# First loads over two queues, expert weights loaded in two later parts, and layer-norm work spread over the turns

### What does this kernel compute?

```python
h = x + attn(layernorm(x), ctx, ctx, Wq, Wk, Wv, Wo, bq, bk, bv, bo)
t = layernorm(h)                                   # 2048 tokens
shared = sum_s gelu(t @ shared_up[s].T) @ shared_down[s].T
probs  = softmax(t @ router_w.T);  top_p, top_i = top_k(probs, 4)
gate   = zeros.at[top_i].add(top_p)
routed = sum_r (gelu(t @ routed_up[r].T) * gate[:, r]) @ routed_down[r].T
out = h + shared + routed
```

### What does the change do?

- SyncE's queue issues `x` part 0, the identity, `wq`, `bq` and the other parts of `x`, then the nine constants. ScalarE's queue issues `wk`, `ctx` 0, `bk` and `ctx` 1. Of the six DMAs of the first operands (batch 0, half 0) three go over ScalarE's queue.
- `ctx` has three buffers in place of two, and is loaded one turn ahead.
- The expert weights have buffers of their own (before, they lay in `probs`). The up weights are loaded at the end of turn 2 and the down weights at the end of turn 4; they are split in thirds in turns 3 to 8.
- Parts 3 and 4 of `x` get their statistics, normalisation and transposes in turns 2 and 3; parts 2 to 4 are normalised by ScalarE, with a shift that VectorE works out.
- `bo` is added to `x` by batch, one batch (two tiles) in each turn, and not by four tiles in turn 2.
- The bias product and its addition move from the end of turn 0 to turn 1, and the memsets are shared out otherwise; `zeros_1` writes half as many elements, as f32.
- TensorE does matmuls on a zeroed tile (10 at the start, 2 in turn 0, 10 at its end) whose result nobody reads.
- The steps of batch 7 (and one of batch 6) come some units later, in one more turn, which also holds one more early chunk.

```diff
-    LAST_LAG = 4
+    LAST_LAG = 5
...
-        early_units = ((8, 10), (1, 2, 4, 6, 8, 10), (0, 1, 2, 4, 6, 7, 8, 9, 10))
+        early_units = ((8, 10), (1, 2, 4, 6, 8, 10), (0, 1, 2, 4, 6, 7, 8, 9, 10), (0,))
...
-        xn_units = {(0, 9): 1, (1, 4): 2, (1, 7): 3, (1, 10): 4}
+        xn_units = {(0, 9): 1, (1, 4): 2, (2, 8): 3, (3, 8): 4}
+        act_xn_units = {(1, 1): 2, (2, 5): 3, (3, 5): 4}
+        late_x = {2: 3, 3: 4}
...
+        w_units = {(3 + n, 7): (which, n % 3) for n, which in enumerate(("up",) * 3 + ("dn",) * 3)}
...
@@ sync
-            for dst, src in ((wq_sb, wq_t), (wk_sb, wk_t), (bq_sb, bq), (bk_sb, bk)):
+            for dst, src in ((wq_sb, wq_t), (bq_sb, bq)):
                 sp.dma_start(dst[:, :], src).then_inc(w_in, 16)
+            for q in range(1, len(X_PARTS)):
+                load_x(q)
...
+                    if (c, half) == (0, 0) and n % 2 == 1:
+                        continue
                     sp.dma_start(qk_op[side][pair_rows[n], heads, :, :], qk[rows, a:b + 1:b - a, :]).then_inc(op_in[half], 16)
...
-                    for q in range(2, len(X_PARTS)):
-                        load_x(q)
-                    for dst, src in ((up_f[:, 0:P], sup_t), ..., (spr_b[:, :, :], spread)):
-                        sp.dma_start(dst, src).then_inc(ff_in, 16)
...
+                if turn.at == 2:
+                    for dst, src in ((up_f[:, 0:P], sup_t), (up_f[:, P:NCH * P], rup_t)):
+                        sp.dma_start(dst, src).then_inc(up_in, 16)
+                if turn.at == 4:
...
@@ gpsimd
-                    if isinstance(turn.at, int) and turn.at == 2 and t % 3 == 2:
-                        add_bo(t // 3)
+                    if t == 2 and turn.batch(2) is not None:
+                        add_bo(turn.batch(2))
+                    if (turn.at, t) in w_units:
+                        which, n = w_units[turn.at, t]
+                        pool.wait_ge(w_hi, w_order[turn.at, t])
+                        lo_part(...).then_inc(w_lo, 1)
...
-                    pool.wait_ge(w_hi, 1)
-                    lo_part(up_l, up_f, up_h).then_inc(w_lo, 1)
-                if turn.at == 1:
-                    pool.wait_ge(w_hi, 2)
-                    lo_part(dn_l, dn_f, dn_h).then_inc(w_lo, 1)
...
@@ scalar
+            act.dma_start(wk_sb[:, :], wk_t).then_inc(w_in, 16)
+            act.dma_start(ctx[0][:, :], ctx_t[:, 0:S]).then_inc(ctx0_in, 16)
+            act.dma_start(bk_sb[:, :], bk).then_inc(w_in, 16)
+            act.dma_start(ctx[1][:, :], ctx_t[:, S:2 * S]).then_inc(ctx1_in, 16)
...
-                    if isinstance(turn.at, int) and (turn.at, t) == (0, 9):
-                        zeros_1(1)
+                    if (turn.at, t) == (0, 10):
+                        operands_0()
...
+                    if (turn.at, t) in act_xn_units:
+                        q = act_xn_units[turn.at, t]
+                        act.wait_ge(shift1, q - 1)
+                        for a in range(*X_PARTS[q]):
+                            nc.scalar.activation(xn[:, a, :], x2[:, a, :], ACT.Identity, bias=nmr1[:, a:a + 1],
+                                                 scale=rs1[:, a:a + 1]).then_inc(xn_done, 1)
...
-                if turn.at == 0:
-                    act.wait_ge(ff_in, 16 * 5)
-                    nc.scalar.copy(up_h[:, :], up_f).then_inc(w_hi, 1)
-                    nc.scalar.copy(dn_h[:, :], dn_f).then_inc(w_hi, 1)
...
@@ vector
-                        for q in range(2, len(X_PARTS)):
-                            stats_1(q)
+                    if t == 1 and turn.at in late_x:
+                        stats_1(late_x[turn.at])
...
+                    if (turn.at, t) == (0, UNITS - 1):
+                        dve.wait_ge(c_in, 16 * 9)
+                        nc.vector.tensor_copy(bv_all[:, :], ...).then_inc(bv_spread, 1)
+                        stats_1(2)
...
-                    if isinstance(turn.at, int) and turn.at == 1 and t in (3, 6):
-                        apply_1(2 + t // 3)
...
@@ tensor
+            def warm_up(n):
+                for _ in range(n):
+                    mm(psum[:, BANK_M + 2, :], warm[:, 0:P], warm[:, :], start=True, stop=True)
...
+                    if (turn.at, t) == (0, 8):
+                        warm_up(2)
...
                 if turn.at == 0:
-                    pe.wait_ge(c_in, 16 * 9)
-                    pe.wait_ge(bv_spread, 1)
-                    mm(psum[:, BANK_B, 0:E], bv_all[:, :], wo_sb[:, :], start=True, stop=True).then_inc(bv_ps, 1)
-                    pe.wait_ge(bo_done, 1)
+                    warm_up(10)
...
+            pe.wait_ge(warm_set, 1)
+            warm_up(10)
             pe.wait_ge(id_in, 16)
```

More of the change, by code:

```diff
@@ L136, in xattn_moe_kernel @@
         halfs = sb("halfs", [P, NTT], F32)
-        ctx2 = [sb(f"ctx{s}", [E, S], F32) for s in range(2)]
+        nmr1 = sb("nmr1", [P, NTT], F32)
+        ctx = [sb(f"ctx{n}", [E, S], F32) for n in range(3)]
         qk2 = [sb(f"qk{s}", [P, 6, S], BF16) for s in range(2)]
@@ L148, in xattn_moe_kernel @@
         probs = [sb(f"probs{g}", [P, J * S + J * P], F32) for g in range(G)]
-        up_f, dn_f = probs[2][:, 0:NCH * P], probs[3][:, 0:NCH * E]
+        up_f, dn_f = sb("up_f", [E, NCH * P], F32), sb("dn_f", [P, NCH * E], F32)
+        warm = sb("warm", [P, BANK], BF16)
         o_raw = sb("o_raw", [P, G, S], F32)
@@ L289, in projection, with xn_bank @@
             return turn if t == unit and turn.batch(0) is not None else None
-        xn_units = {(0, 9): 1, (1, 4): 2, (1, 7): 3, (1, 10): 4}
+        xn_units = {(0, 9): 1, (1, 4): 2, (2, 8): 3, (3, 8): 4}
+        act_xn_units = {(1, 1): 2, (2, 5): 3, (3, 5): 4}
+        late_x = {2: 3, 3: 4}
+        def xn_bank(q):
+            return BANK_PV - q % 2 if q < 3 else BANK_A
+        WTHIRD = NCH // 3 * P
+        w_units = {(3 + n, 7): (which, n % 3) for n, which in enumerate(("up",) * 3 + ("dn",) * 3)}
+        w_order = {at: n + 1 for n, at in enumerate(w_units)}
         steps = {
@@ L310, in xattn_moe_kernel @@
             ("router", 6): (10, 5), ("top", 6): (10, 6), ("xl", 6): (10, 4), ("exp", 6): (10, 7), ("is_top", 6): (10, 7),
[L311 to L314, removed]
+            ("chosen", 6): (11, 2), ("gate", 6): (11, 2), ("g_parts", 6): (11, 3), ("gates", 6): (11, 8),
+            ("recip", 7): (10, 1), ("rden", 7): (10, 5), ("o", 7): (10, 7), ("rstd2", 7): (11, 1), ("norm2", 7): (11, 1),
+            ("xn2", 7): (11, 3), ("xl", 7): (11, 4), ("router", 7): (11, 5), ("top", 7): (11, 6), ("is_top", 7): (11, 6),
+            ("exp", 7): (11, 6), ("chosen", 7): (11, 10), ("gate", 7): (11, 10), ("g_parts", 7): (11, 10), ("gates", 7): (12, 0),
         }
@@ L349, in load_x, with load_ctx @@
                 sp.dma_start(x2[:, tiles, :], x_v[:, tiles, :]).then_inc(x_in[q], 16)
-            def load_ctx(c, side, done):
-                start = c * S
-                sp.dma_start(ctx2[side][:, :], ctx_t[:, bass.ds(start, S)]).then_inc(done, 16)
+            def load_ctx(c):
+                sp.wait_ge(v_ps, count(c - 2))
+                sp.dma_start(ctx[c % 3][:, :], ctx_t[:, S * c:S * c + S]).then_inc(ctx_in, 16)
             load_x(0)
             sp.dma_start(id_f[:, :], ident).then_inc(id_in, 16)
-            for dst, src in ((wq_sb, wq_t), (wk_sb, wk_t), (bq_sb, bq), (bk_sb, bk)):
+            for dst, src in ((wq_sb, wq_t), (bq_sb, bq)):
                 sp.dma_start(dst[:, :], src).then_inc(w_in, 16)
+            for q in range(1, len(X_PARTS)):
+                load_x(q)
             def operands(c, side, half):
@@ L380, in turn_of @@
                 c = turn.batch(0)
-                if c is not None and not (isinstance(c, int) and c < 2):
-                    sp.wait_ge(v_ps, count(c - 1))
-                    load_ctx(c, turn.side(0), ctx_in)
                 if isinstance(c, int) and c == 0:
-                    load_ctx(0, 0, ctx_in)
-                    load_x(1)
-                    load_ctx(1, 1, ctx1_in)
                     sp.wait_ge(hrow_zero, 1)
@@ L418, in turn_of @@
                     operands(c, turn.side(0), 0)
+                    if 2 <= c + 1 < NB:
+                        load_ctx(c + 1)
                 c = turn.batch(1)
@@ L421, in turn_of @@
                     maxima(c, turn.side(1), 0)
+                if turn.at == 2:
+                    for dst, src in ((up_f[:, 0:P], sup_t), (up_f[:, P:NCH * P], rup_t)):
+                        sp.dma_start(dst, src).then_inc(up_in, 16)
+                if turn.at == 4:
+                    for dst, src in ((dn_f[:, 0:E], sdown), (dn_f[:, E:NCH * E].rearrange("p (c h) -> p c h", h=E), rdown),
+                                     (spr_b[:, :, :], spread)):
+                        sp.dma_start(dst, src).then_inc(dn_in, 16)
             attention(sp, turn_of)
@@ L433, in _ @@
         def _(pool):
+            nc.gpsimd.memset(warm[:, :], 0.0).then_inc(warm_set, 1)
             nc.gpsimd.memset(zero[:, :], 0.0).then_inc(zero_set, 1)
```

(99 more changed lines are left out.)

31 lines of the change are left out of this document (12 added, 19 removed).

### What did one profiled run look like?

One profiled execution on the slowest core, in us unless ns is written; L12 is line 12 of the kernel. 1 busy time (PEld: TensorE's weight loads), 2 busy tenths in 40 slices (PEclk: granted clock), 3 DMA queues, 4 the chain that ended last, 5 costly groups with the idle time before them and its releaser, 6 DMA issues.

```text
span 216.7 us, 5060 instructions
## 1 busy us (share of the span) xinstructions
PE 185.3 (86%) x1546; PEld 135.4 (62%) x1546; DVE 167.2 (77%) x610; ACT 144.2 (67%) x277; POOL 111.2 (51%) x213
## 2 busy tenths in 40 slices
PE   0650878966999999999999998899986999999992
PEld 0330556654667777777777674477864888787870
DVE  5559798852688999999999896159967497787781
ACT  8373423854776878778787868877655477668551
POOL 8529652695465866858668667623645700000000
PEclk9999997997899999999999999999999699999999
DMA  3487413023133232232322300100000010010011
GB/s 77 98 233 252 107 28 100 2 80 84 43 80 99 63 103 73 77 101 67 105 67 78 82 29 3 33 27 5 3 0 0 2 50 0 3 48 0 13 36 48
DMA packets 23737, 12.99 MB, mean 60 GB/s; under 512 B 4696, under 2 KB 23400, under 8 KB 23712
## 3 DMA queue, kind: packets, MB, share of 16 engines
q1 hardware_dynamic: 23616, 12.65, 21.3%
q0 software_dynamic: 96, 0.03, 0.1%
HBM read 3.86 MB, written 1.05 MB: 23 GB/s over the span
## 4 chain that ended last, share of the span: by engine, by line
PE 51%; DVE 15%; POOL 9%; issue 9%; SPq 8%; DMA 3%; ACT 3%; DVEq 0%; POOLq 0%; ACTq 0%
PE psum L1006 5%; PE psum L988 4%; PE psum L968 4%; SPq L372 4%; DVE sb_masked L815 3%; PE psum L930 3%; PE psum L927 3%; PE psum L928 3%; PE psum L911 3%; PE psum L912 3%; PE psum L910 3%; POOL sb_probs L462 3%; PE psum L919 3%; POOL sb_ex L529 3%; DMA sb_x<-in_x 2%
## 5 line engine op out<-in xcount | busy, mean ns | idle before, releaser
L626 ACT ACTIVATE sb_probs<-psum 128x512 f32<-128x512 f32 x96 | 54.3, 603 | 7.9 <-PE psum L988 6.6
L462 POOL TENSOR_SCALAR_AFFINE_SELECT sb_probs<-sb_probs 128x256 f32<-128x256 f32 (+1 forms) x96 | 45.2, 488 | 18.7 <-ACT sb_probs L626 17.8
L815 DVE CUSTOM_DVE_ANT_0 sb_masked<-psum,sb_fut_w 128x256 bf16<-128x256 f32 x128 | 47.4, 418 | 4.7 <-PE psum L968 4.6
L570 ACT ACTIVATE sb_probs<-psum 128x512 f32<-128x512 f32 x36 | 21.6, 600 | 18.1 <-PE psum L912 18.0
L968 PE MATMUL psum<-sb_qk_op 96*128 96x256 bf16 x128 | 26.1, 290 | 8.4 <-issue 6.4
L712 DVE TENSOR_TENSOR sb_probs<-sb_probs,psum 128x512 f32<-128x512 f32 x32 | 21.9, 683 | 9.8 <-ACT sb_probs L570 9.8
L821 DVE TENSOR_REDUCE sb_mx<-psum 128x4 f32<-128x512 f32 x32 | 21.6, 675 | 7.8 <-PE psum L974 7.6
L988 PE MATMUL psum<-sb_qk_op 128*128 128x256 bf16 x128 | 24.9, 277 | 1.0 <-ACT sb_probs L626 0.7
L719 DVE TENSOR_TENSOR sb_hid_l<-sb_probs,sb_hid_h 128x512 fp32r<-128x512 f32 x36 | 24.7, 685 | 0.2
L576 ACT CAST sb_hid_h<-sb_probs 128x512 fp32r<-128x512 f32 x36 | 22.1, 614 | 2.7 <-DVE sb_probs L712 2.7
L1006 PE MATMUL psum<-sb_probs,sb_v_op 128*32 128x256 f32 x256 | 20.9, 398 | 1.9 <-POOL sb_probs L462 1.0
(11 more groups left out here) (116 smaller groups left out, 415.1 us busy)
## 6 DMA issues: line engine op xcount, KB each, us to landing
sb_qk_op<-sb_qk SPq DMA_DIRECT2D x96, 64.0 KB
sb_ctx<-in_ctx_t SPq DMA_DIRECT2D x8, 128.0 KB, 2.3
sb_num<-sb_o_raw SPq DMA_DIRECT2D x8, 128.0 KB, 2.1
out<-sb_o_raw SPq DMA_DIRECT2D x4, 256.0 KB, 2.3
sb_x<-in_x SPq DMA_DIRECT2D x3, 256.0 KB, 5.7
sb_probs<-in_rup_t SPq DMA_DIRECT2D x1, 512.0 KB, 5.8
sb_probs<-in_rdown SPq DMA_DIRECT2D x1, 512.0 KB, 6.2
sb_x<-in_x SPq DMA_DIRECT2D x2, 128.0 KB, 2.4
```

The source lines that it names most:

```text
L462: nc.gpsimd.affine_select(out=v, in_=v, compare_op=ALU.is_ge, fill=0.0, base=0, pattern=[[0, v.shape[1]], [1, P]], channel_multiplier=-1). ...
L570: nc.scalar.activation(gel[buf[k]], psum[:, k % UP_BANKS, :], ACT.Gelu).then_inc(u_gelu, 1)
L626: nc.scalar.activation(probs[g][:, u * BANK:(u + 1) * BANK], psum[:, BANK_S + n % SB, :], ACT.Exp, scale=float(DH) ** -0.5).then_inc(s_exp, 1)
L815: nc.vector.tensor_tensor_reduce(masked[:, 2 * (t % 4) + n, :], psum[:, BANK_M + t % MB, S * n:S * n + S], fut_w[:, :], -1.0, 3.0e38, ALU. ...
```

### How long did it take before?

| | before |
|---|---|
| time, median of 3 (lowest to highest) | 217.01 us (214.48 to 219.2) |
| profiled execution, own time / span | 218.47 us / 216.7 us |
| mean granted TensorE clock | 0.974 |
| busy, TensorE / VectorE / ScalarE / GpSimd | 185.3 / 167.2 / 144.2 / 111.2 us |
| TensorE busy in 0 to 15, 15 to 30, 30 to 45, 45 to 60 us | 5.06, 8.35, 12.28, 12.43 us |
| longest waits of TensorE | 6.6 us for the first `ctx`, 6.4 us ahead of the first maxima |

### Faster or slower?

Run time went up by 1.5%.

| | before | after |
|---|---|---|
| time, median of 3 (lowest to highest) | 217.01 us (214.48 to 219.2) | 219.65 us (219.28 to 219.82) |
| ratio to before, 95% interval | | 1.0152 [1.0097, 1.0207] |
| profiled execution, own time / span | 218.47 / 216.7 us | 219.65 / 217.9 us |
| mean granted TensorE clock | 0.974 | 0.942 |

The kernel is 1.5% slower, where 208.0 us had been forecast. From the page after: the busy line, TensorE's row of the 40 slices and the granted clock of each slice.

The account below looks back on a forecast made before the run. TensorE (VectorE beside it) bounds the middle; waits through DMAs, VectorE and GpSimd bound the first 55 us. Gains of 5.5, 1.5 and 3.5 make 10.5 us, less 1.5: 217.0 - 9 = 208.0 us, between 202.5 and 213.0.

Parts of the forecast that it names:

- 1.5 given back: After turn 3's projections: weight splits and normalisations in full turns, expert loads in SyncE's queue and last-turn waits cost 1.5 us.
- First operands: Start of the kernel: with expert loads gone and three DMAs on ScalarE's queue, TensorE starts near 17 us, 5.5 us gained.
- Turn 1: VectorE's normalisations leave the chain and idle matmuls bring TensorE to its pace earlier: about 1.5 us gained.
- Turn 2: GpSimd's bias additions, 5.0 us of the chain's first 60 us, become 0.6 us a turn: 3.5 us counted as gained.
- From there the work is the same: From the projections of turn 3 on, the 10.5 us gain should reach the end, less 1.5 us taken back.
- The strongest other way: GpSimd's splits and the loads stretch turns 3 to 8 by 1.5 us each: about 217 us; within 2% had chance 0.11.
- The end: Last turns: later places of batch 7's steps may save a little, no size given; waits in the extra turn counted as cost.

### Why was the prediction wrong?

The forecast was 208.0 us, with 10.5 us gained by the projections of turn 3 and 1.5 given back; measured were 219.65 us against 217.01.

**The main cause.** The change is slower because parts 3 and 4 of `x` were moved into turns 2 and 3 as a hand-over over three engines in units close together: reciprocal root on GpSimd (1.05 us, behind a bias addition, the low part of q and k and a mask), shift on VectorE, four normalisations on ScalarE (1.65 us). Every engine runs its stream in order, so in each of the two turns VectorE stood up to 2.3 us, ScalarE 2.4 us and TensorE 2.5 and 2.6 us, and TensorE's granted clock, 1.00 before the first stop, was 0.52 in 40 to 46 us. With only the places of these instructions changed, the kernel took 213.61 us, and with the parts back in turn 1, 212.43 us: 7.2 us less than the changed kernel, 0.9866 [0.982, 0.9913] of before. Both kept a granted clock of 1.00 from 34 us on; how much of the 6 to 7 us is the stops and how much the clock was not parted. The Trainium skill ("TensorE: Matmul & The Clock Gate", section "HAM oscillation — how this bites in real kernels") tells of a matmul kernel in which TensorE falls back to the lower clock in its waits for DMAs and pays for it in every tile. The trace shows the same behind waits for other engines, with a granted clock of 0.52 behind one stop and 0.72 behind the other; but the kernel before had stretches at 0.50 in this part too (36 to 38 and 52 to 54 us), so against it the stops weigh more than the clock.

**First operands: right.** They were to start near 17 us and not 22.60, for 5.5 us; they started at 17.87, for 4.7 us. The queue of SyncE was free of the expert loads, and half of the first DMAs went over ScalarE's. The Trainium skill ("DMA: Bandwidth & Descriptors", section "Issuing engines are not separate DMA queues") says that a second issuing engine saves only the time of issuing; that fits here, where these issues had taken 0.7 us each, but no run here parted that share from the loads taken out.

**Turn 1: near in size, wrong in one reason.** 1.5 us had been expected from VectorE's normalisations leaving and from idle matmuls bringing TensorE to its pace; it came to 2.1 us. At the start of GpSimd's low part of q and k in turn 2 (an instruction once a turn, whose starts give the lengths of turns here) the changed kernel was 6.8 us ahead, against a forecast of 7.0: the first operands fell short by 0.8 us and turn 1 gave 0.6 more, so the closeness is in part luck. 1.9 us of the lead came from having parts 3 and 4 out of turn 1, and was paid back in turns 2 and 3. The pace was misread as well: 0.85 us for a pair of f32 matmuls was only its piece of the chain, and the timeline has that pair at 1.06 us, in a stretch at the lower clock. And the idle matmuls had no part in the time: without them the kernel took 219.46 us and was 0.4 us later at that instruction.

**Turn 2: the step that failed.** The forecast took the 5.0 us of bias additions off GpSimd's part of the chain, counted 3.5 us of it as gained, and noted the full ScalarE and GpSimd without following what was put in the place of the additions: the hand-over was a term put at nothing there. Turn 2 became 2.6 us longer (19.0 against 16.4), and the additions took 0.73 us a turn where 0.6 had been taken. With the parts of `x` out of it, turn 2 took 13.6 us, 2.8 us less than before, so the gain of 3.5 was nearly there to be had.

**"From there the work is the same": also wrong.** Turn 3 holds part 4's hand-over and the first split, and took 18.6 us against 13.2. The 1.5 us given back for splits, normalisations and loads was mis-sized: turns 3 to 6 alone lost 8.2 us. The strongest other way, splits and loads stretching turns 3 to 8 by 1.5 us each to about 217 us, had the better total but not the cause. Turns 4 to 6 lost 0.9 us each; with the expert and `ctx` loads moved in SyncE's order they lost 0.3 each, the splits staying where they were, but the whole kernel still took 219.55 us, as turn 1, which now held the loads, grew by 1.4 us. With the `ctx` loads alone moved (and the parts of `x` in turn 1) the three turns gained 0.5 us in all, so the expert loads seem to be the larger part, which no run shows by itself. What is left there, and 1.8 us of turn 3, stays open; the splits and the bias additions were not tried by themselves.

**The end: a small gain foreseen only vaguely.** That batch 7's later places "may as well save a little" was worth 2.5 us: with the old places the changed kernel took 222.11 us. This hid part of the loss.

### What carries over to other kernels?

Before moving work into a stage that has room on average, follow its hand-overs instruction by instruction: with in-order engines, a chain over three of them in units close together stopped all of them here, and TensorE with them. Put each link of such a chain a good part of a turn behind the one that feeds it; here that alone gave back 6.0 us with the same instructions. A queue whose issues fill a turn (SyncE here) is to be counted as a full engine, and a load placed ahead of an urgent store can be paid by whoever waits for the store: in turn 6 TensorE stood 1.0 us for the maxima that way.

### What did the runs show of the hardware?

- The granted clock is given as 1.00 at the start of the record also where the matmuls show the lower pace: without the idle matmuls it reads 1.00 in 16 to 24 us, while a masked group (L1021) takes 0.63 us at 19.5 us, and 0.38 later at full clock. The kernel before reads 1.00 throughout its first 30 us with 0.63 us for the same matmul at 23.4 us. In the first stretch the durations have to be read, not the clock, and mean clocks of kernels with different starts can't be compared.
- Ten matmuls on zeroed data at the start (4.00 us in all) brought the first pair of f32 products from 1.19 to 0.67 us at 6.9 us, but the granted clock was down to 0.57 in 8 to 16 us, with twelve more of them begun in that stretch.
- GpSimd's reciprocal root takes 0.73 us for 128x2 elements and 1.05 us for 128x4.
